# Three graph-attention layers in one block each, and GpSimd fetches for the third slot of both signed GCN passes

## The edit

Attention: `NodePhase` and `attention_nodes` are gone. Layer 0's z and scores are computed by TensorE and ScalarE inside `edge_slots`; the rest of the node work opens `attention_layer`. The scores are spread by 25 TensorE transposes of a broadcast column into PSUM, where the search reads them. The shifts go out, and come back broadcast, in five blocks of five groups, each while the search goes on; ScalarE issues these transfers. The sums are taken out chunk by chunk. The chunk borders move from (0, 512, 1536, 2560, 3125) to (0, 512, 1536, 2048, 3125). All marks of layer 0 are loaded in its block, and the moves of edge records that were in the node blocks are in the search (10, 8, 8 for the three layers, before 4, 2, 2 and 6 each).

Signed passes: in chunks 25 to 299 of the near pass and 5 to 299 of the far pass only two slots are looked up (6 matmuls). GpSimd fetches the third slot's 128 rows with an indirect DMA, six buffers deep, and ScalarE multiplies them by the weights. The near pass fetches from `term_rows`, which ScalarE's terms are stored to at its start.

```diff
-MOVED_NODES = (4, 2, 2)
-MOVED_SEARCH = 6
+MOVED_SEARCH = (10, 8, 8)
+SHIFT_BLOCKS, BLOCK_GROUPS = 5, 5
-CUTS = (0, 512, 1536, 2560, N)
+CUTS = (0, 512, 1536, 2048, N)
...
 # edge_slots, ScalarE (TensorE turns x and multiplies by w_first)
+                for n, tiles in enumerate(batches):
+                    act.wait_ge(x_out, n + 1)
...
+                    nc.scalar.activation(x_turned[0:D, 0:cols], k.psum[0:D, 6, 0:cols], ACT.Copy).then_inc(x_copied, 1)
+                    act.wait_ge(z_out, n + 1)
...
+                    nc.scalar.activation(k.z[:, at, 0:D + 2], got[:, :, 0:D + 2], ACT.Copy)
+                    nc.scalar.activation(k.d_low[:, at], got[:, :, D + 2], ACT.Copy).then_inc(z_taken, 1)
...
 # attention_layer, TensorE
+                pe.wait_ge(scored, 1)
+                for t in range(NT):
+                    last = nc.tensor.transpose(k.psum[:, t // 4, t % 4 * P:t % 4 * P + P],
+                                               k.z[:, t, D + 1:D + 2].broadcast_to([P, P]), k.ident[:, :])
+                last.then_inc(spread, 1)
...
 # attention_layer, VectorE
-                    v.tensor_tensor_reduce(out=products, in0=marks[:, g, :], in1=s_all[0:GROUP, :],
+                    v.tensor_tensor_reduce(out=products[g % 2], in0=marks[:, g, :], in1=s_all,
...
+                    if g % BLOCK_GROUPS == BLOCK_GROUPS - 1:
+                        y, at = g // BLOCK_GROUPS, slice(g + 1 - BLOCK_GROUPS, g + 1)
...
+                        v.scalar_tensor_tensor(shifts[0:GROUP, y, 1, :], d_group, SLOPE, e_max[:, at],
+                                               ALU.mult, ALU.subtract).then_inc(shifts_made, 1)
...
 # attention_layer, ScalarE
+                for y in range(SHIFT_BLOCKS):
+                    act.wait_ge(shifts_turned, y + 1)
...
+                    act.dma_start(att.shift_rows[y, :, :].rearrange("a (g p) -> (a g) p", p=GROUP), shifts_t[:, y, 0:GROUP])\
+                        .then_inc(rows_out, 16)
+                    act.wait_ge(rows_out, 16 * (y + 1))
+                    for to, row in ((shift_1, 0), (shift_2, 1)):
+                        act.dma_start(to[:, y * BLOCK_NODES:(y + 1) * BLOCK_NODES],
+                                      att.shift_rows[y, row, :].partition_broadcast(P)).then_inc(shifts_in[y], 16)
...
 # edge_pass, GpSimd
+def edge_fetches(kind):
+    return {"edges": range(0), "near": range(NT, NCHUNK), "far": range(FIRST_FETCH, NCHUNK)}[kind]
...
+                if kind == "near":
+                    pool.wait_ge(terms_in, 16)
+                for n, c in enumerate(FETCHES):
+                    if n >= FETCH_SLOTS:
+                        pool.wait_ge(fetch_taken, n - FETCH_SLOTS + 1)
+                    pool.indirect_dma_start(fetch[:, n % FETCH_SLOTS, :], None, k.term_rows if kind == "near" else table,
+                                            bass.IndirectOffsetOnAxis(k.slot_row[:, c:c + 1], 0))\
+                        .then_inc(fetch_in[n % FETCH_SLOTS], 16)
...
 # edge_pass, ScalarE
+                def weigh_fetched(c):
...
+                    for j in range(2):
+                        last = nc.scalar.activation(msg[:, c % MSG_SLOTS, SLOTS - 1, j * D:(j + 1) * D],
+                                                    fetch[:, n % FETCH_SLOTS, j * D:(j + 1) * D], ACT.Copy,
+                                                    scale=k.slot_w[:, at, j:j + 1])
+                    last.then_inc(fetch_taken, 1)
...
 # edge_pass, TensorE
-                    for s in range(SLOTS):
+                    for s in range(looked_slots(c)):
```

More of the change, by code:

```diff
@@ L299, in _, with score_weights @@
                 v.tensor_copy(k.tile_first[:, :, :], first_i[:, :, :])
+def score_weights(k, chain, out, product, layer):
+    v = k.nc.vector
+    chain.link(v.memset(out[:, :], 0.0))
+    v.tensor_copy(out[0:D, 0:D], k.weight[f"W0{layer}"][:, :])
+    v.memset(out[D:D + 1, D:D + 1], 1.0)
+    chain.link(v.tensor_copy(out[D:D + 1, 0:D], k.weight[f"b_0{layer}"][D:D + 1, :]))
+    for j, name in enumerate(("a_src", "a_dst")):
+        chain.link(v.tensor_tensor(product[:, :], out[:, 0:D], k.weight[f"{name}{layer}"][0:D + 1, :], ALU.mult))
+        chain.link(v.tensor_reduce(out[:, D + 1 + j:D + 2 + j], product[:, :], AX.X, ALU.add))
 def edge_slots(k, meta):
@@ L325, in edge_slots @@
         ps_before, ps_all = k.psum[:, 4, 0:1], k.psum[:, 5, 0:1]
+        RESULT, AT_ONCE = D + 3, 4
+        w_first, w_score, x_turned = sb("w_first", [D + 1, RESULT]), sb("w_score", [D + 1, D]), sb("x_turned", [D + 1, AT_ONCE * P])
+        w_made, x_out, x_copied, z_out, z_taken = sem("w_made"), sem("x_out"), sem("x_copied"), sem("z_out"), sem("z_taken")
+        batches = [range(t, min(t + AT_ONCE, NT)) for t in range(0, NT, AT_ONCE)]
         with nc.Block() as block:
@@ L356, in _ @@
                 v.memset(ones[:, :], 1.0)
+                score_weights(k, chain, w_first, w_score, 0)
+                v.memset(x_turned[D:D + 1, :], 1.0).then_inc(w_made, 1)
                 dve.wait_ge(loaded, 4 * 16)
@@ L465, in _ @@
                 nc.tensor.matmul(ps_carry, link[:, :], tails[:, :], start=True, stop=True).then_inc(pe_done, 1)
+                pe.wait_ge(w_made, 1)
+                for n, tiles in enumerate(batches):
+                    for j, t in enumerate(tiles):
+                        last = nc.tensor.transpose(k.psum[0:D, 6, j * P:(j + 1) * P], k.x[:, t, :], k.ident[:, :])
+                    last.then_inc(x_out, 1)
+                    pe.wait_ge(x_copied, n + 1)
+                    if n:
+                        pe.wait_ge(z_taken, n)
+                    for j, t in enumerate(tiles):
+                        last = nc.tensor.matmul(k.psum[:, 7, j * RESULT:(j + 1) * RESULT], x_turned[:, j * P:(j + 1) * P],
+                                                w_first[:, :], start=True, stop=True)
+                    last.then_inc(z_out, 1)
                 pe.wait_ge(row_in, 5)
@@ L956, in attention_layer @@
         tops = sb("tops", [P, NPAD])
+        products = (tops[0:GROUP, :], k.acc[0:GROUP, :, :].rearrange("p t c -> p (t c)")[:, 0:NPAD])
         chunk = [slice(a, b) for a, b in zip(CUTS, CUTS[1:])]
-        s_in, marks_used, step, shift_step = sem("s_in"), sem("marks_used"), sem("step"), sem("shift_step")
-        rows_out, d_in = sem("rows_out"), sem("d_in")
-        shifts_in = [sem(f"shifts_in{c}") for c in range(NQ)]
+        least_in, least_out, scored, spread = sem("least_in"), sem("least_out"), sem("scored"), sem("spread")
+        marks_used, step = sem("marks_used"), sem("step")
+        shifts_made, shifts_turned, shifts_copied = sem("shifts_made"), sem("shifts_turned"), sem("shifts_copied")
+        rows_out = sem("rows_out")
+        shifts_in = [sem(f"shifts_in{y}") for y in range(SHIFT_BLOCKS)]
         counts_in = [sem(f"counts_in{c}") for c in range(NQ)]
         topped, raised, masked, used = (sem(n) for n in ("topped", "raised", "masked", "used"))
-        sums_taken, turned = sem("sums_taken"), sem("turned")
+        sums_taken, last_taken, turned = sem("sums_taken"), sem("last_taken"), sem("turned")
         sums = k.psum_cols(0, D + 1, N)
-        sums_t = s_all[0:D + 1, 0:N]
+        sums_t = shift_1[0:D + 1, 0:N]
         RESULT = D + 1 if last_layer else D + 3
@@ L969, in attention_layer @@
         w_score, floor = sb("w_score", [D + 1, D]), sb("floor", [D + 1, 1])
-        z_ready, sums_taken_act = sem("z_ready"), sem("sums_taken_act")
-        TAKE = 3 * BANK
+        z_ready = sem("z_ready")
+        node_tiles = [[t for t in range(NT) if a < (t + 1) * TN <= b] for a, b in zip(CUTS, CUTS[1:])]
+        LAST_HALF = 5 * BANK
         def back(s, c):
@@ L981, in load_counts @@
                     sp.dma_start(counts[:, chunk[c]], att.counts[s * P:(s + 1) * P, chunk[c]]).then_inc(counts_in[c], 16)
[L983 to L986, removed]
+                late = range(NGROUP // MARK_LOADS) if layer == 0 else ()
+                for y in late:
+                    att.load_marks(sp, y)
+                    if y:
+                        staged.load(sp)
                 for c in range(NQ):
                     load_counts(0, c)
-                late = range(EARLY_MARKS, NGROUP // MARK_LOADS) if layer == 0 else ()
-                for y in late:
-                    att.load_marks(sp, y)
+                for _ in range(MOVED_SEARCH[layer] - len(late[1:])):
                     staged.load(sp)
[L993 to L1004, removed]
                 for s in range(NT):
@@ L1018, in _ @@
                     dve.sem_inc(sm, NQ)
[L1019 to L1031, removed]
+                if layer:
+                    share, s, d = k.dinv[:, :, 0], k.per_node[:, 1, :], k.per_node[:, 2, :]
+                    chain.link(v.tensor_scalar(share, k.acc[:, :, D], 1e-30, None, ALU.max))
+                    chain.link(v.reciprocal(share, share))
+                    for j, to in enumerate((s, d)):
```

(125 more changed lines are left out.)

222 lines of the change are left out of this document (38 added, 184 removed).

## The computation

```python
# block 0: three attention layers (relu between them)
z = h @ W.T + b
e = leaky_relu(concat([z[src], z[dst]]) @ aW.T + ab, 0.01)[:, 0]
m = segment_max(e, dst);  ex = exp(e - m[dst]);  den = segment_sum(ex, dst)
h = segment_sum((ex / den[dst])[:, None] * z[src], dst)
# block 1: mean over incoming edges of an MLP of (x[row], edge_attr), then a node MLP
# block 2: eight relations, sum over r of segment_sum((edge_type == r) * (x[src] @ Wrel[r]), dst), relu
# block 3: two signed GCN layers: weights w split in w+ and w-
deg = segment_sum(w, dst) + 1;  dinv = where(deg > 0, rsqrt(deg), 0)
gcn = segment_sum((x @ W.T)[src] * (dinv[src] * w * dinv[dst])[:, None], dst) + (x @ W.T) * dinv**2 + b
h   = relu(gcn(x, w+, W1p) - gcn(x, w-, W1n))
out = relu(gcn(h, w+, W2p) - gcn(h, w-, W2n))
```

## Baseline

| | us |
|---|---|
| time, median of 3 (3937.74 to 3943.08) | 3942.7 |
| the profiled execution: its time, its span | 3951.2, 3949.5 |
| busy in the span: PE, DVE, ACT, POOL | 2915.0, 2988.8, 1381.2, 1363.3 |
| L1062, 300 times, busy; idle before it, waiting for shift_rows | 307.3; 32.1 |
| L1071, 300 times, busy | 288.5 |
| L1705, 283 indirect fetches on POOL in the relation pass, busy | 282.6 |
| L1521 in the far pass, 2700 matmuls, busy | 201.2 |
| L1533 in the near and in the far pass, 1800 matmuls each, busy | 260.5, 252.9 |

### Its profile

One profiled execution on the slowest core, in us unless ns is written; L12 is line 12 of the kernel. 1 busy time (PEld: TensorE's weight loads), 2 busy tenths in 40 slices (PEclk: granted clock), 3 DMA queues, 4 the chain that ended last, 5 costly groups with the idle time before them and its releaser, 6 DMA issues. The chain is left out here.

```text
span 3949.5 us, 77728 instructions
## 1 busy us (share of the span) xinstructions
PE 2915.0 (74%) x25845; PEld 2101.1 (53%) x25845; DVE 2988.8 (76%) x6838; ACT 1381.2 (35%) x2684; POOL 1363.3 (35%) x1109
## 2 busy tenths in 40 slices
PE   0068788888408706814859999799999799979995
PEld 0045555555302201211239999656666589969994
DVE  6977777777389888978977777555555499968887
ACT  0034444444205404503539999433333210010000
POOL 0034545444357776856820000055555100000000
PEclk9998888888559958957969999899999899989997
DMA  8935657465548728826947776122222133423331
GB/s 308 375 122 156 181 152 185 151 177 155 152 142 288 242 70 262 292 71 203 295 143 219 220 218 216 43 70 68 68 68 67 38 98 104 109 56 89 87 93 38
DMA packets 453434, 601.34 MB, mean 152 GB/s; under 512 B 92031, under 2 KB 340820, under 8 KB 452670
## 3 DMA queue, kind: packets, MB, share of 16 engines
q1 hardware_dynamic: 409246, 465.08, 39.5%
q0 software_dynamic: 34592, 68.90, 5.8%
q10 hardware_dynamic: 9216, 62.44, 3.9%
HBM read 359.63 MB, written 230.82 MB: 150 GB/s over the span
## 5 line engine op out<-in xcount | busy, mean ns | idle before, releaser
L1138 PE MATMUL psum<-a_probs,z 128*65 128x512 f32 (+1 forms) x1050 | 446.8, 559 | 143.3 <-DVE a_probs L1071 142.0
L878 POOL DMA_INDIRECT slots<-bc_rec,idx x400 | 392.2, 980 | 402.8 <-ACT bc_rec L838 303.0
L498 POOL DMA_INDIRECT slots<-h,idx x256 | 442.0, 1727 | 252.0 <-DMA h<-recs 179.5
L1106 ACT ACTIVATE a_tops<-a_tops,a_s_low 128x1024 f32<-128x1024 f32 (+2 forms) x300 | 284.1, 947 | 566.8 <-DVE a_tops L1062 561.8
L1728 DVE TENSOR_SCALAR rp_hot_dst<-rp_ramp,slot_key 128x696 bf16<-128x696 f16 x900 | 298.6, 401 | 226.7 <-PE psum L1872 225.4
L1138 PEld LDWEIGHTS psum<-a_probs,z 128*65 128x65 f32 x1050 | 121.9, 138 | 468.7 <-DVE a_probs L1071 297.0
L1705 POOL DMA_INDIRECT rp_fetch<-piece_rows,slot_row x283 | 282.6, 999 | 240.4 <-PE psum L1872 183.5
L1062 DVE SCALAR_TENSOR_TENSOR a_tops<-table,a_s_rest,big 128x1024 f32<-128x1024 f32 (+2 forms) x300 | 307.3, 1024 | 32.1 <-DMA big<-shift_rows 32.1
L1071 DVE SCALAR_TENSOR_TENSOR a_probs<-a_tops,a_counts 128x1024 f32<-128x1024 f32 (+2 forms) x300 | 288.5, 963 | 0.0
L1800 ACT ACTIVATE rp_msg<-psum 128x192 bf16<-128x192 f32 (+1 forms) x456 | 176.1, 387 | 306.8 <-PE psum L1846 283.9
L757 PE MATMUL psum<-acc 128*128 128x512 f16 x1000 | 190.3, 335 | 105.7 <-DVE acc L726 53.7
(11 more groups left out here) (454 smaller groups left out, 6660.6 us busy)
## 6 DMA issues: line engine op xcount, KB each, us to landing
a_counts<-edge_counts SPq DMA_DIRECT2D x150, 512.0 KB
slots<-big ACTq DMA_DIRECT2D x60, 1012.5 KB
ep_rec<-slots SPq DMA_DIRECT2D x60, 1012.5 KB, 5.9
edge_counts<-bc_counts SPq DMA_DIRECT2D x12, 3125.0 KB
hot_rows<-ep_hot_src SPq DMA_DIRECT2D x300, 96.0 KB
sp_hot_src<-hot_rows SPq DMA_DIRECT2D x300, 96.0 KB
sq_hot_src<-hot_rows SPq DMA_DIRECT2D x300, 96.0 KB
recs<-bc_rec SPq DMA_DIRECT2D x100, 270.0 KB
```

Source lines behind the costliest of these rows:

```text
L498: pool.indirect_dma_start(k.slots, bass.IndirectOffsetOnAxis(k.idx[:, at:at + 1], 0), self.rows[y][:, t, :], None).then_inc(self.scattered ...
L878: pool.indirect_dma_start(k.slots, bass.IndirectOffsetOnAxis(k.idx[:, first + t:first + t + 1], 0), rec[:, j, t, :], None).then_inc(scatte ...
L1106: nc.scalar.activation(tops[:, cols], tops[:, cols], ACT.Exp, bias=s_low[:, s:s + 1])\
L1138: last = nc.tensor.matmul(sums[:, a:b], k.z[:, s, 0:D + 1], probs[:, a:b], start=s == 0, stop=True, skip_group_check=True)
```

## A guess before measuring

VectorE was taken to pace attention and GpSimd's fetches, at 1.33 us a chunk, both signed passes. From 3942.7 us, 100 gained in attention and 136 lost in the passes gave about 3979 us, range 3925 to 4035.

## Measured

New time over old: 1.061, so slower.

The changed kernel takes 4180.1 us in the median of ten runs, the kernel before 3939.1 us in the runs beside it: 1.061 of its time (95% interval 1.059 to 1.063), 241 us slower. The profiled executions have spans of 4175.5 and 3949.5 us, a difference of 226 us.

The account below looks back on a forecast made before the run.

Parts of the forecast that it names:

- -100 us in attention: Attention layers, paced by VectorE: earlier scores, shorter joins, pipelined shifts and tail, less some costs, gain about 100 us.
- +136 us in the signed passes: Near and far passes: one indirect fetch a chunk loses 90 us near and 46 us far, together 136 us.
- GpSimd becomes the pace of both passes: Near and far passes: consecutive fetches start 1.30 us apart, 0.98 busy and 0.30 issue; with 0.03 added, 1.33 a chunk.
- my 386: Near pass: 275 fetches at 1.33 us behind a start near 20 us make 386 us against 296, 90 lost.
- against 400: Far pass: 295 fetches at 1.33 us and 8 of start make 400 us against 354, 46 lost.
- The 0.03 us a chunk: Signed passes: allowance added to each fetch's 1.30 us for VectorE in GpSimd's way.
- From node work to the first search: First attention layer: 49.6 us shrink to about 12, a short chain and the first load of marks; 38 us saved.
- 19 us lost, not 8: Attention: scores read from PSUM and GpSimd's denser moves may cost 8 us.
- Between layers: Attention, last masks to next search: 37 us should become about 17, so 20 us saved at each of two joints.
- my 24: Attention: VectorE waits 32.1 us for shift rows in three layers; five pipelined blocks should hide about 24.
- The last tail: End of attention: the last tail gives 7 us.
- The rival: Signed passes: fetches issue at 0.98 us, near breaks even, far gains about 40, some 3810 us; unlikely, any faster outcome 0.17.

## Afterwards

### Why the prediction was wrong, point by point

I forecast 3979 us, slower, from -100 us in attention and +136 us in the signed passes. The kernel takes 4180 us, outside my range of 3925 to 4035. The direction was right, the size was not.

**The main cause: an unbroken row of GpSimd's indirect fetches brings TensorE nearly to a stand.** With the attention part of the change alone the kernel took 3877.7 us; with the fetches 4180.1. With 200 and 250 fetches issued one right behind the other beside the old passes, into buffers that nobody reads, TensorE did 37 matmuls in 100 us where it does 1522 without, and the kernel took 4498.8 us. The lookups in that stretch start 2.80 us apart although the program has no wait between them. The same kind of fetches, 100 and 120 of them each issued after the last had landed, left the passes at 298.9 and 354.2 us, against 296.1 and 353.3 without any. Fetching in every second chunk, which puts pauses between the fetches, brought the changed kernel from 4180.1 to 3873.3 us.

**The step that failed: "GpSimd becomes the pace of both passes", at 1.33 us a chunk.** GpSimd's own pace was read nearly rightly: its fetches follow at 1.26 us when it does not wait, and I had read 1.30. The failure is in taking that pace for the pass's, with TensorE free beside it. In the near pass of the changed kernel TensorE starts 9.4, 11.0, 9.8, 7.9, 4.1 and 1.2 matmuls a microsecond beside the first to the sixth fetch of a row, and 5.2 in the pauses of some 2 us behind the rows. I read this as a cycle: the row holds TensorE up, so the chunk is not finished, so no buffer comes free, so GpSimd must pause, and TensorE goes on from the end of the pause. That is joined from these numbers and not shown by a run of its own. The fetches come 1.63 and 1.60 us apart in the mean in the two passes. Near: 472.8 us against my 386 (176 lost, not 90). Far: 476.5 against 400 (122 lost, not 46). My own rows held a warning that I did not weigh: in the relation pass, from which the pace came, 131 of its 138 rows of fetches are of two, with a pause of 0.9 us behind each; only one is of six. The 0.03 us a chunk that I added for VectorE in GpSimd's way measured nothing, as the pace did not rise above 1.30 us; what was missing was a term for TensorE.

**What waits for a buffer is not always short of buffers.** The profile after names ScalarE's weighing as what GpSimd waits for, 109 us in the near pass. Twelve buffers for six made it 4214.4 us, and message and destination rings of 8 with lookups 5 ahead 4239.6 us. Neither more buffers nor deeper rings were what lacked; with the rings the rows of fetches without a pause grew from about 5 to 5.5 and more.

**TensorE's clock follows.** In the stretch with unread fetches the granted clock was 0.50, the lower of its two levels (1.2 of 2.4 GHz), after TensorE had all but stopped; in the near pass of the changed kernel it was 0.86, in the same pass before 1.00. The busy time of the adding matmuls there rose from 260.5 to 302.3 us.

**A rule that is not to be stretched.** The Trainium skill, "SBUF — State Buffer", section "Who interferes with whom", says of the ports of SBUF: "PE and ACT never wait on anyone." For the ports this may hold, and no run here tests it. Whoever takes it to say that nothing beside TensorE can slow it would expect the unread fetches to cost nothing, and they cost 272 us in the near pass. The measurement decides.

**Attention: the mechanism was right, the sum too high.** I expected 100 us; alone it measured 71 us (ratio 0.985, 0.979 to 0.990), and the trace of the changed kernel shows the edge pass 82.8 us earlier. Of these, 8.8 us are a start that is earlier by as much (1024.0 for 1032.8 us); the other 74 are made up as follows. From node work to the first search 19.3 us were left for the 12 expected, since the search of the first layer waits 14.9 us for its marks: 30 us saved, not 38. That search then takes 98.9 us for 85.4, with more waits for marks in it, and the other two 88.0 for 85.4: 19 us lost, not 8. Between layers 17.9 and 19.0 us are left for 37.1 and 37.0, where 17 were expected: 37 us saved, not 40. From a search's end to the first mask 22 us in three layers became 2, and the masks and sums of the three layers changed by +1, -2 and -1 us: 23 us saved for my 24 (VectorE's wait for the shift rows fell from 32.1 to 3.3 us). The last tail gave 2.3 us, not 7: from the last mask to the edge pass 62.8 us for 65.1.

**The rival.** The way to a faster kernel that I named, fetches at 0.98 us, did not come: the 0.30 us stood between them as the rows said. Its sum was also off: 3942.7 less 100 and 40 is 3803, not 3810.

### What to carry to other kernels

A gather on GpSimd can be priced neither by its issue time alone nor by rows of a stage in which it pauses: look in the trace for the longest unbroken row, and ask what TensorE does meanwhile. If fetches must run beside dense matmuls, leave GpSimd pauses (here one fetch for every second chunk, or one in flight at a time, did no harm), and do not expect deeper buffers to help. And measure the two halves of a change apart: here 71 us gained stood behind 302 us lost.

### What the runs showed of the hardware that was not expected

- Indirect DMAs issued by GpSimd 0.30 us behind each other nearly stop TensorE, whoever reads them: 37 matmuls in 100 us for 1522, with the DMA engines 20% busy. One at a time, 3.1 to 3.3 us apart in the mean, they do next to nothing: 1526 matmuls in 100 us. The cost is far from proportional to their number: with two fetches and then a pause of 0.9 us, as in the relation pass, TensorE's signals are on time (0.01 to 0.02 us in the median).
- The hold builds up along a row: in the near pass of the changed kernel TensorE starts 11.0 matmuls a microsecond beside the second fetch and 1.2 beside the sixth. Once held, beside the unread fetches, it does one matmul or weight load every 1.40 us through all the lookups of a chunk, though the fetches come every 1.25 us.
- The profile shows it in disguise: TensorE idle "issue", VectorE and ScalarE waiting for TensorE although its matmuls seem finished, both starting within a hundredth of a microsecond. Some semaphore records are missing in such stretches.
- Through what the fetches hold TensorE (its instruction supply, its semaphores, something shared) was not settled. Slow loading of instructions is not what the trace shows: in 240 us of held TensorE there is one 16 KB transfer on the instruction queue q8, in 1.3 us, and without fetches there are 30 in the same stretch, of 1.0 us in the median. The runs do not separate the pause between fetches from the number in flight: the unread fetches that did no harm were not only further apart but also alone in flight. Nor was the shortest pause tried that frees TensorE, or whether plain DMAs issued by GpSimd do the same. Whether the recording of the profile has a part in the hold is open too.
